# A Mamba and mixture-of-experts block: drives on GpSimd without hold rules, and new issue tables

## The diff under test

`clear_of`, the table `BESIDE` and the wait that they gave to a drive are removed; a drive then waits for its B row, for `du` at the first step of a direction, and for the scan four steps back. The side tables of all engines but SyncE are laid out anew: pieces stand at other steps, in another order on TensorE and ScalarE, and partly in another PSUM bank. The pieces themselves, the steps' own work and the rings are as before.

```diff
--- before.py
+++ after.py
@@ -52,21 +52,20 @@
 
 
 
-PE_SIDE = {0: "convB0/1 ybB0/0 convB1/1 ybB1/0", 1: "out/0 xdB/1 attT/0 dtB0/1 dtB1/0", 2: "zB0/0", 5: "zB1/1 ln2T/1", 7: "ln1T/0", 9: "gr0/0 hid0a/1 router/0 hid0b/0 deB0/1 deB1/0 gr1/0", 10: "hid1a/1", 11: "hid1b/0", 12: "eo0/0 eo1/1 gr2/0 hid2a/0", 16: "gr3/1 hid2b/1 ybF0/0 ybF1/0 convF0/1 convF1/0 zF0/1 zF1/0", 17: "xdF/1 hid3a/0", 18: "hid3b/1", 21: "dtF0/1 dtF1/0", 22: "eo2/1 eo3/0 hid4a/1 hid4b/0 hid5a/1 hid5b/0", 25: "eo4/1", 26: "eo5/0 deF0/1 deF1/0 hid6a/1 hid6b/0 hid7a/1 hid7b/0 eo6/1 eo7/0"}
-ACT_SIDE = {1: "gbnow", 3: "uB0", 4: "yB0 uB1 yB1", 6: "att xdB dtB0 dtB1", 7: "spBexp", 8: "xn2", 9: "zB0 zB1", 10: "xn1", 11: "mod2 mod1 uDB gr0", 12: "raw0a spBadd raw0b spBln", 13: "deB0 gapexp", 14: "deB1 gr1 gelu0 gelu1a gelu1b", 16: "gr2 comb0", 18: "raw2a gr3 raw2b", 19: "yF0 gelu2 yF1", 21: "uF0 uF1 zF0 zF1", 23: "xdF gelu3a gelu3b", 24: "dtF0 dtF1", 25: "spFexp", 26: "spFadd", 27: "uDF raw4a raw4b gelu4 gelu5a gelu5b", 29: "spFln", 30: "deF0", 31: "deF1 raw6a raw6b gelu6 gelu7a gelu7b"}
+PE_SIDE = {0: "convB0/0 convB1/1 ybB0/0 ybB1/0", 1: "out/0 xdB/1 attT/0 dtB0/1", 3: "zB0/0 dtB1/1", 6: "ln2T/1 gr0/1", 7: "zB1/0 hid0a/1 ln1T/0", 9: "hid0b/0 router/1", 11: "deB0/1 deB1/0", 12: "gr1/0 gr2/1 hid1a/1", 13: "hid1b/0 hid2a/1 eo0/0", 14: "gr3/0 eo1/1", 16: "hid2b/0 ybF0/1 ybF1/0 convF0/1 convF1/0 zF0/1 zF1/0 xdF/1", 18: "hid3a/1", 20: "hid3b/1 dtF0/0 eo2/1 dtF1/0", 22: "eo3/0 hid4a/1 hid4b/0 hid5a/1", 24: "hid5b/0", 26: "eo4/1 eo5/0 deF0/1 deF1/0 hid6a/1 hid6b/0 hid7a/1 hid7b/0 eo6/1 eo7/0"}
+ACT_SIDE = {2: "gbnow", 3: "uB0", 4: "yB0 yB1", 6: "uB1 att xdB dtB0", 7: "zB0", 8: "dtB1 gr0 xn2", 9: "mod2 zB1 xn1", 11: "spBexp mod1 raw0a spBadd raw0b", 12: "spBln", 14: "deB0 deB1 gr1 gelu0 gelu1a gelu1b", 16: "gr2 raw2a", 17: "gapexp gr3 comb0", 19: "raw2b yF0 yF1", 20: "uDB uF0", 21: "uF1 zF0", 22: "zF1 xdF", 23: "gelu2 gelu3a", 24: "gelu3b dtF0", 26: "dtF1 spFexp spFadd", 27: "raw4a raw4b gelu4", 28: "gelu5a spFln gelu5b", 30: "deF0 deF1 raw6a raw6b gelu6 gelu7a", 31: "gelu7b uDF"}
 DVE_PRE = {1: "gateB", 17: "gateF"}
-DVE_SIDE = {3: "ln1", 5: "res", 10: "route", 14: "recip", 16: "comb1", 25: "comb2 comb3", 27: "comb4", 28: "comb5", 31: "comb6 comb7"}
-POOL_SIDE = {5: "finish", 8: "root", 12: "gap", 15: "duB weigh", 31: "duF"}
-BESIDE = {0: "2+", 1: "2", 2: "3+", 3: "2", 4: "3", 5: "3+", 6: "1", 7: "2", 8: "3", 9: "2", 11: "3+", 12: "2", 13: "2", 14: "3+", 16: "1+", 18: "2+", 19: "2", 20: "1+", 22: "1+", 23: "2", 24: "3", 26: "1", 28: "1", 31: "3"}
+DVE_SIDE = {4: "ln1", 5: "res", 11: "route", 16: "recip", 17: "comb1", 24: "comb2", 25: "comb3", 28: "comb4 comb5", 31: "comb6 comb7"}
+POOL_SIDE = {2: "finish", 8: "root", 14: "gap", 15: "duB", 17: "weigh", 31: "duF"}
 SP_SIDE = {5: "x_in", 7: "x1 store", 10: "rowsB", 24: "rowsF"}
 
 
 
-PE_LAST = {0: "convB0/1 ybB0/0 convB1/1 ybB1/0", 1: "out/0 xdB/1 attT/0 dtB0/1 dtB1/0", 2: "zB0/0", 5: "zB1/1 ln2T/1", 9: "hid0a/1 router/0 hid0b/0 deB0/1 deB1/0", 10: "hid1a/1", 11: "hid1b/0", 12: "eo0/0 eo1/1", 14: "hid2a/0", 16: "hid2b/0 ybF0/0 ybF1/1", 17: "hid3a/0", 18: "hid3b/0 eo2/1", 20: "eo3/0 hid4a/0", 21: "hid4b/0", 23: "hid5a/1", 24: "hid5b/0", 25: "tyb0/y0 eo4/0", 27: "tout0/y0 eo5/1 tatT0/y0 hid6a/0", 28: "hid6b/0 hid7a/1 tln0/y0 hid7b/0", 31: "eo6/0 trt0/y0 eo7/1 th00/0"}
-ACT_LAST = {1: "gbnow", 3: "uB0", 4: "yB0 uB1 yB1", 6: "att xdB dtB0 dtB1", 7: "spBexp", 8: "xn2", 9: "zB0 zB1", 10: "spBadd", 11: "mod2 uDB", 12: "raw0a raw0b spBln", 13: "deB0 deB1 gapexp", 14: "gelu0 gelu1a gelu1b", 16: "comb0", 17: "raw2a raw2b", 18: "yF0", 20: "gelu2 yF1 gelu3a", 21: "gelu3b", 24: "raw4a", 26: "raw4b gelu4 gelu5a gelu5b", 27: "ty0", 29: "tatt0 raw6a", 30: "raw6b", 31: "txn0 gelu6 gelu7a gelu7b tmod0"}
+PE_LAST = {0: "convB0/0 ybB0/1", 2: "ybB1/0 convB1/1 out/0 xdB/1 attT/0 dtB0/1 dtB1/0", 3: "zB0/1", 5: "ln2T/0", 7: "zB1/1", 9: "hid0a/1 router/1 deB0/0 hid0b/1 hid1a/1 deB1/0 hid1b/1 hid2a/0", 13: "eo0/0", 15: "eo1/1", 16: "hid2b/1", 17: "hid3a/1 ybF0/0", 19: "ybF1/0 hid3b/1 eo2/0", 21: "eo3/1 hid4a/0 hid4b/1 hid5a/0", 24: "hid5b/1", 25: "tyb0/0 eo4/y0 eo5/1 tout0/y0 hid6a/0 tatT0/1 hid6b/y0 hid7a/1 eo6/y0 tln0/0 hid7b/1", 26: "trt0/y0 eo7/0", 31: "th00/0"}
+ACT_LAST = {3: "gbnow", 4: "yB0 uB0", 6: "uB1 yB1", 8: "att xdB dtB0 dtB1 xn2", 9: "zB0", 10: "spBexp zB1 mod2", 11: "raw0a spBadd", 12: "spBln", 13: "deB0 raw0b", 14: "gelu0 gelu1a deB1 raw2a uDB", 15: "gapexp gelu1b", 16: "comb0", 19: "raw2b", 20: "gelu2 gelu3a yF0", 21: "yF1", 23: "gelu3b", 24: "raw4a", 25: "raw4b gelu4 gelu5a", 27: "ty0 gelu5b tatt0", 28: "raw6a raw6b gelu6", 29: "gelu7a", 30: "txn0", 31: "tmod0 gelu7b"}
 DVE_PRE_LAST = {1: "gateB", 17: "gateF", 25: "tgate0"}
-DVE_LAST = {5: "res", 10: "route", 14: "recip", 16: "comb1", 21: "comb2", 22: "comb3", 26: "comb4", 28: "comb5", 29: "tres0", 31: "comb6 tra0 comb7"}
-POOL_LAST = {5: "finish", 8: "root", 12: "gap", 15: "duB", 16: "weigh", 31: "troot0"}
+DVE_LAST = {6: "res", 11: "route", 14: "recip", 16: "comb1", 23: "comb2 comb3", 26: "comb4 comb5", 27: "tres0", 29: "comb6", 30: "tra0", 31: "comb7"}
+POOL_LAST = {6: "finish", 9: "root", 15: "gap duB weigh", 31: "troot0"}
 
 FFN = [f"hid{e}{h}" for e in range(NE) for h in "ab"] + [f"eo{e}" for e in range(NE)]
 AFTER = ("gbnow gap weigh ybB0 ybB1 out attT ln2T router yB0 yB1 att xn2 mod2 gapexp gateB res route recip x1".split() + FFN
@@ -1440,27 +1439,6 @@
                 pool.wait_ge(delta_done, ND * (q + 1))
                 nc.gpsimd.tensor_tensor(du[:, d], delta[:, d], u[:, d], ALU.mult).then_inc(du_done, 1)
 
-            def clear_of(t, s, i, beside, with_side):
-
-
-                at = s - beside - 1
-                c = i - 1 if at >= 0 else i - 2
-                last_table = isinstance(i, int) and i == NCH - 1 and at >= 0
-                pieces = [p for p in (DVE_LAST if last_table else DVE_SIDE).get(at % NSTEP, "").split()
-                          if p[0] != "t" and not (last_table and p in NEXT) and (p == "ln1" or not isinstance(c, int) or c >= 0)]
-                if with_side and pieces:
-                    piece = pieces[-1]
-                    if piece == "ln1":
-                        return norm_s, norm_base(c + 2) + 2 * TT
-                    if piece == "res":
-                        return norm_s, norm_base(c + 3)
-                    if piece == "route":
-                        return route_s, ROUTE * (c + 1)
-                    if piece == "recip":
-                        return recip_s, c + 1
-                    return comb_s, NE * TT * c + TT * (int(piece[4:]) + 1)
-                return hc_done, t - beside - 1
-
             def drive_step(i, t, q, d, n, head):
                 r = n % RING
                 pool.wait_ge(b_loaded[r], 16 * (NS // RING * q + n // RING + 1))
@@ -1468,9 +1446,6 @@
                     pool.wait_ge(du_done, q + 1)
                 if head >= RING:
                     pool.wait_ge(scan_done, t - RING + 1)
-                rule = BESIDE.get(NS * d + n, "0")
-                if rule != "0" and head > RING:
-                    pool.wait_ge(*clear_of(t, NS * d + n, i, int(rule[0]), rule[1:] == "+"))
                 if first_chunk(q - 2 * LC - 1):
                     b = n // (NS // 2)
                     nc.gpsimd.tensor_tensor(pairs(drive, r), du[:, d, :, b * SEQ:(b + 1) * SEQ].unsqueeze(1)
```

## What the kernel has to compute

```python
delta = jax.nn.softplus(jnp.einsum('blr,dr->bld', dt, dtW) + dtB)
A = -jnp.exp(Alog)
def step(h, ins):
    d_t, B_t, C_t, u_t = ins
    dA = jnp.exp(d_t[:, :, None] * A)
    h = h * dA + (d_t * u_t)[:, :, None] * B_t[:, None, :]
    y_t = jnp.einsum('bdn,bn->bd', h, C_t)
    return (h, y_t)
...
x = x + ga * attn_ref(h, ...)          # both directions, 0.5 * (y_fwd + y_bwd)
h = _layernorm(x, axis=-1) * (1 + cb) + sb
x = x + gb * ffn_ref(h, router_w, w1, w2)   # top 2 of 8 experts, gelu
```

## Baseline

| what | value |
|---|---|
| median of the timed runs | 1177.96 us (1175.21 to 1183.32, 3 runs) |
| profiled execution, its own time | 1173.59 us |
| its span in the trace | 1171.8 us |
| TensorE busy | 926.3 us (79%) |
| VectorE busy | 1027.9 us (88%) |
| ScalarE busy | 894.5 us (76%) |
| GpSimd busy | 752.4 us (64%) |
| granted TensorE clock, mean | 0.904 |

### One profiled run, no edit

The page is one execution under the profiler, slowest core; times in us unless marked ns, Lnnn a source line. Parts: engine busy times, 40 slices in busy tenths (PEclk is TensorE's granted clock), DMA queues, the critical chain, the costliest instruction groups (busy, mean ns, idle before and its releaser), DMA issues. The chain is left out here.

```text
span 1171.8 us, 16894 instructions
## 1 busy us (share of the span) xinstructions
PE 926.3 (79%) x5128; PEld 694.6 (59%) x5128; DVE 1027.9 (88%) x953; ACT 894.5 (76%) x1363; POOL 752.4 (64%) x444
## 2 busy tenths in 40 slices
PE   6657858888877878789888888778787898886778
PEld 4456554746556555656657475565556566575567
DVE  1688999899999998999989899899999999898964
ACT  5775747979777986988779787779869887787643
POOL 1486676865678566775677656785667756766520
PEclk9777879899989999799988999899997999987899
DMA  4344344335354435444343353544344443444300
GB/s 176 116 123 132 119 144 144 120 98 163 119 152 123 133 116 144 129 121 138 110 145 128 99 163 115 150 127 131 116 141 130 125 136 110 143 128 127 99 28 10
DMA packets 82520, 145.58 MB, mean 124 GB/s; under 512 B 8880, under 2 KB 17328, under 8 KB 82352
## 3 DMA queue, kind: packets, MB, share of 16 engines
q1 hardware_dynamic: 82480, 145.08, 40.6%
HBM read 141.90 MB, written 3.15 MB: 124 GB/s over the span
## 5 line engine op out<-in xcount | busy, mean ns | idle before, releaser
L1481 POOL TENSOR_TENSOR drive<-du,b_sb 128x1024 f32<-128x1024 f32 x240 | 587.2, 2470 | 314.3 <-DVE hc L1134 263.5
L1119 DVE TENSOR_TENSOR_SCAN state<-decay,drive 128x1024 f32<-128x1024 f32 x256 | 579.6, 2277 | 38.4 <-ACT decay L833 25.7
L833 ACT ACTIVATE decay<-delta,amat 128x510 f32<-128x510 f32 x480 | 309.4, 681 | 87.0 <-DVE state L1119 85.9
L1134 DVE TENSOR_TENSOR hc<-state,c_sb 128x2048 f32<-128x2048 f32 x120 | 323.8, 2699 | 9.7 <-PE yT L461 9.7
L461 PE MATMUL yT<-wt,hc 128*128 128x128 f32 x1920 | 267.4, 301 | 52.2 <-DVE hc L1134 52.2
L461 PEld LDWEIGHTS yT<-wt,hc 128*128 128x128 f32 x1920 | 248.6, 157 | 82.0 <-DVE hc L1134 52.6
L559 PE MATMUL bank<-h2T,wt 128*128 128x512 f32 x224 | 125.4, 669 | 39.4 <-DVE acc L1174 22.6
L410 PE MATMUL bank<-hT,wconv 128*128 128x512 f32 x256 | 126.8, 646 | 10.9 <-ACT u L762 10.9
L565 PE MATMUL bank<-wt,g 128*128 128x128 f32 x896 | 109.7, 280 | 13.0 <-ACT g L911 12.4
L565 PEld LDWEIGHTS bank<-wt,g 128*128 128x128 f32 x896 | 105.1, 195 | 21.6 <-ACT g L911 20.5
L833 ACT ACT_TABLE_LOAD x77 | 98.8, 1283 | 1.3
(11 more groups left out here) (212 smaller groups left out, 1195.6 us busy)
## 6 DMA issues: line engine op xcount, KB each, us to landing
b_sb<-bc_rows SPq DMA_DIRECT2D x256, 256.0 KB, 3.8
c_sb<-bc_rows SPq DMA_DIRECT2D x256, 256.0 KB, 3.6
wt<-wpack SPq DMA_DIRECT2D x1, 2304.0 KB, 11.2
x_in<-x_l SPq DMA_DIRECT2D x8, 256.0 KB, 3.8
x<-x_l SPq DMA_DIRECT2D x7, 256.0 KB, 2.9
out_l<-acc SPq DMA_DIRECT2D x7, 256.0 KB, 3.0
bc_rows<-xdbl SPq DMA_DIRECT2D x16, 64.0 KB, 2.4
wt<-wpack SPq DMA_DIRECT2D x1, 966.0 KB, 6.2
```

The costliest lines, as they stand in the source:

```text
L833: nc.scalar.activation(seqs(decay, r)[:, k, :, here], delta[:, d, k, :].rearrange("p (b t) -> p b t", b=CB)[:, :, here], ACT.Exp, scale=am ...
L1119: nc.vector.tensor_tensor_scan(state[:, n % SB, :][:, rng], decay[:, n % DRING, :][:, rng], drive[:, r, :][:, rng], 0.0, ALU.mult, ALU.add ...
L1134: nc.vector.tensor_tensor(hc[:, n % HB:n % HB + 2], state[:, n % SB:n % SB + 2, :].rearrange("p j (k c) -> p j k c", k=ND), c_sb[:, n % CR ...
L1481: nc.gpsimd.tensor_tensor(seqs(drive, r), du[:, d].rearrange("p k (b t) -> p k b t", b=CB), b_sb[:, r, :].rearrange("p (b t) -> p b t", b= ...
```

## Measured

Slower: a run takes 8.5% more time than it did.

| what | before | after |
|---|---|---|
| median of the timed runs, together | 1176.86 us (4 runs) | 1276.68 us (1274.59 to 1279.02, 4 runs) |
| ratio to before | | 1.0852, 95% interval 1.0824 to 1.0881 |
| span of the profiled execution | 1171.8 us | 1277.2 us |
| VectorE busy | 1027.9 us | 1033.8 us |
| ScalarE busy | 894.5 us | 1002.3 us |

The kernel became 8.5% slower. VectorE, which ran 88% of the span before, did only 5.9 us more; its waits grew by 99.1 us, and the two add up to nearly the whole 105.4 us of the span.

The account below looks back on a forecast made before the run. VectorE was taken to bound the kernel, busy 129.50 of 140 us in a middle stretch. Longer hc waits added 20 us over seven iterations, the tables were credited with about 6 us, giving 1192 us, range 1166 to 1220.

Parts of the forecast that it names:

- the tables were credited with 6 us of gain: Side tables of the engines: the new layout was expected to save about 6 us in the whole run.
- some 5 us either way: Scans' waits for drives and decays, and waits for TensorE: the new tables may move them by this much.
- exclude each other: VectorE's hc and GpSimd's drive cannot run together; whoever is in goes first, about 7 us of waiting an iteration.
- hc wins the moment: Even steps: a scan's end releases both hc and drive; hc needs no new event and should start first, the drive behind it.
- The +20 us: Longer hc on VectorE without the holds: 10 us of waiting an iteration against 7, over seven iterations.
- The worst case that the prediction named: Drives on GpSimd win at most hc starts, costing 2 us each; the time ends above 1220 us.
- The freedom given to the drives: Drives on GpSimd come earlier without holds, but scans waited for them only 9.1 us in all, so little to gain.

## Review

### Why the prediction missed

The forecast was 1192 us, from 1166 to 1220; measured were 1276.68 us, 8.5% above the kernel before. The main cause is the new layout of the side tables: with the old holds put back beside them the kernel took 1289.51 us, and with the old tables and no holds 1191.05. In the layout it is above all ScalarE: it changes its function table 247 times instead of 171, at 1.283 us each, and it stands in side pieces that come before their inputs. Both delay the decays that VectorE's scans wait for (80.1 us of such waits, 28.0 before), and the Gelus that TensorE's second matmul of the experts waits for (71.3 us, 12.4 before), so that VectorE's sums over the experts come late too (53.7 us of waits, 15.9 before).

**The step that failed: the tables were credited with 6 us of gain.** The prediction read the waits for decays (25.7 us, the largest group of them), allowed the new tables to move them and TensorE's by some 5 us either way, and took 6 us off for the tables; without holds, the new ones cost 85.6 us (1191.05 to 1276.68). It did not read the diff's ScalarE table as a list of function changes. Exp for the decays runs in every step, so each step with a Silu, Gelu or Ln piece costs one load in and one load out. The old table has 11 such steps in an iteration, 22 loads; the new one has 15, and in one of them the order Gelu, Ln, Gelu takes four loads by itself, 32 loads. The trace has 22 loads in one period before (341.39 to 479.13 us) and 32 after (520 to 673 us). Seven iterations times ten loads times 1.283 us is 90 us of ScalarE's time, on an engine that was busy 76% of the span:

```profile
L833 ACT ACT_TABLE_LOAD x77 | 98.8, 1283 | 1.3
```

That is the row of the kernel before (exp's own reloads, count, busy time, mean ns) from which it could have been worked out blind. How much of it reaches the end was measured: with 69 loads added to the untouched kernel before, it took 48.9 us more (one execution), and with the changed kernel's pieces regrouped, those of one function family side by side, so that 247 loads became 169, it took 1238.79 instead of 1276.68 us, 37.9 us less. The regrouping moved pieces besides, so its figure is that of loads and places together. By these two, some 0.5 to 0.7 us of a load's 1.283 show in the time, not all. The Trainium skill's page "ScalarE: Activation LUTs", section "What ACT_TABLE_LOAD costs", gives about 1,283 ns for the load, which the trace has to the nanosecond, and a drain of about 1,380 ns on top for each switch. The drain does not show here: in the changed kernel ScalarE's exp ends at 561.69 us, the load runs from 561.71 for 1.28 us, and its Silu begins at 563.00, so here a switch is 1.3 us. The Trainium skill's same page, section "Table sets: the hidden batching unit", has the rule to batch activations by set. The regrouping does so, and the kernel with it was faster by those 37.9 us.

**The second part of the same step: where pieces stand.** After the regrouping, ScalarE was idle for 27% of the span, and scans still waited 77 us for its decays in their largest group. ScalarE waited up to 3.1 us for the experts' weights and up to 4.2 us for a delta in PSUM, with the next decays queued behind. Four small moves of pieces on ScalarE and one on VectorE (mostly by one step, so that the inputs were there), at equal loads, brought 1205.85 us, 33 us less, and the scans' wait for decays fell by 44.7 us (77.2 to 32.5). The 33 us are shown for the moves together, not for each one.

**The holds: right for the old tables, not for the kernel as changed.** The prediction said that hc (VectorE's multiply of two states by C) and drive (GpSimd's) exclude each other, that hc wins the moment at which a scan releases both, and that the missing holds cost about 3 us an iteration in longer hc, 20 us in all. With the holds alone taken out, the kernel took 1191.05 us, 15.6 us more; the mean hc grew from 2,699 to 2,898 ns, 24 us over 120 of them, 3 us an iteration. In the changed kernel the term came out at about a quarter of its size (the mean hc is 2,746 ns, 5.7 us more in all), and without the holds that kernel is 12.8 us faster than with them (1276.68 against 1289.51). The +20 us were worked out as if the tables had stayed. Who wins is seen in the changed kernel, GpSimd above, VectorE below:

```profile
520.79 4.32 POOL L1456 TENSOR_TENSOR drive<-du,b_sb 128x1024 f32<-128x1024 f32 x1 [1.90 <-DVE state L1118]
...
520.62 2.27 DVE L1133 TENSOR_TENSOR hc<-state,c_sb 128x2048 f32<-128x2048 f32 x1
```

The hc that starts 0.17 us earlier keeps its 2.27 us, and the drive takes 4.32 us instead of 2.35. The worst case that the prediction named, a drive that wins at most hc starts, did not happen, and it is not why the time went beyond the range. The Trainium skill's page "SBUF — State Buffer", section "SBUF: two separate sides", says that VectorE and GpSimd share a port pair as an exclusive lock for a whole instruction, where VectorE has two inputs in SBUF and GpSimd reads SBUF; these two rows agree with it: the hc is not lengthened at all, and the drive, of 2.35 us when it is alone, ends 2.22 us after the hc.

**The freedom given to the drives was not where time was to be had.** Scans waited 9.1 us for drives before. In the changed kernel they wait 2.6 us, and 10.9 us with the holds put back. So the freed drives gave back some 7 us there, while the tables laid out with them lost 52 us of decay waits (28.0 to 80.1).

**TensorE's slower clock was not tested by itself.** Its mean granted clock fell from 0.904 to 0.873, and a matmul of the experts' second layer took 315 ns instead of 280. Two runs say that the time does not follow it. With 69 loads added to the kernel before, TensorE was busy for 927.7 us, as before (926.3), and 48.9 us were lost all the same. With the old holds beside the new tables TensorE was busy for 14.6 us less in the profiled execution than in that of the changed kernel (959.9 against 974.5, clock 0.885), and the kernel took 12.8 us more. How much of the experts' 53.7 us of waiting is due to slower matmuls stays open.

The loss in parts, as far as the runs split it: fewer loads, with the moves that this took, about 38 us (69 loads added to the old kernel cost 49), places of pieces about 33 us, holds about 16 us by the run with the old tables, and some 15 us left between the kernel with regrouped and moved pieces (1205.85) and the old tables without holds (1191.05). The last is about 12 us if each is taken against its own runs of the kernel before (1.0227 and 1.0129). That rest was not taken apart; a wait for the experts' second matmul of 32.7 us, against 23.3 us with the old tables and no holds, is a candidate that was only read from the trace. The parts need not add up in another order: putting the old holds back beside the new tables took 1289.51 us, 12.8 us more and not less.

### What to carry to other kernels

When a layout of side work changes, walk the ScalarE list in order with its function families written beside it and count the changes: each is 1.283 us of ScalarE here, and with ScalarE busy 76% of the time about half of it reached the end. Then look for in-order queues in which a piece stands ahead of its input, since what the bottleneck needs next stands behind it; the sign is that the bottleneck waits for an engine that itself has much idle time. Hold rules and tables are one design: with the old tables the holds were worth 16 us, with the new ones they cost 13.

### What was not expected of the hardware

An hc never waited for more than one drive: in no trace of the seven kernels did an hc take over 4.49 us, which is its own 2.27 us and less than one drive of 2.35. So with the old tables free drives cost hc 0.2 us on average, and GpSimd took the delay instead: 2,994 ns a drive instead of 2,470.

And ScalarE's idle quarter hid only about a third of the added table loads. The 69 loads made 97 us of work and lengthened VectorE's waits by 65.0 us; 14.3 us of that came back as VectorE was busy for less, with hc at 2,548 ns instead of 2,699, and the time grew by 48.9 us. That the loads show because each stands in line ahead of the next decays fits the scans' wait for decays in that run (75.9 us against 25.7), but no run moved the same loads to places where ScalarE is idle.
